# Down products of batches 5 and 6 moved into the attention's first two batches, their rope additions given to POOL, and the last three batches' part writes spread

## The diff under test

- The down products of batches 5 and 6 leave the first stage. Their hidden layers are kept in `h_kept`. Each of the four places of attention batches 0 and 1 that `PROJ` names, and that carried nothing there before, gets one tile (12 matmuls of 128 columns). ACT takes each tile out by a Tanh and a Copy of 128x128, in place of one Silu of 128x512 per batch, and POOL makes the gate from both by a product and a sum.
- The rope additions of batches 5 and 6 go from DVE to POOL; ACT waits for POOL's result before it makes the high parts.
- The early row-maximum tile 5 moves from batch 5's places to batch 4's third, and batch 5 keeps two tiles.
- The 27 part writes of batches 5 to 7 are interleaved with the attention's DMA work, where 18 were (of batches 6 and 7).
- The bias gates of batches 5, 6 and 7 are moved to attention steps (1,1), (2,1) and (3,0). POOL has four attention batches written out instead of two. `low_parts` of batches 5 and 6 keep their order beside the new additions.

```diff
--- before.py
+++ after.py
@@ -28,10 +28,15 @@
 PREPARED = 12
 
 
-EARLY = {3: (0, 1, 2), 4: (3, 4), 5: (5, 6, 7), 6: (8, 9)}
+EARLY = {3: (0, 1, 2), 4: (3, 4, 5), 5: (6, 7), 6: (8, 9)}
+
+
+KEPT = (5, 6)
+
+LATE_GATES = 4
 
 WRITE_BATCHES = 5
-LAST_WRITES = (0, 0, 0, 2, 4, 6, 6, 8, 9, 11, 11, 12, 13, 15, 15, 16, 17, 18)
+LAST_WRITES = (6, 8, 9, 11, 13, 15, 15, 17, 18, 20, 20, 21, 22, 24, 24, 25, 26, 27)
 
 LAST_DOWN = ((0, 1), (2,), (3,), ())
 
@@ -139,6 +144,12 @@
         ffn_at = S + 6 * HID
         sg, hT = (pt_flat[:, ffn_at + i * HC * S:ffn_at + (i + 1) * HC * S].rearrange("p (c s) -> p c s", c=HC)
                   for i in range(2))
+
+
+        h_kept, tangent = sb("h_kept", [P, len(KEPT), HC, S]), sb("tangent", [P, len(KEPT), TB, D])
+
+        def hidden_of(b):
+            return h_kept[:, KEPT.index(b), :, :] if isinstance(b, int) and b in KEPT else hT
 
         low = [ctx.enter_context(nc.psum_tensor(f"bank{i}", [P, S], fp32)) for i in range(3)]
         m_ps = [ctx.enter_context(nc.psum_tensor(f"m_ps{i}", [P, ROW_TILES, S], fp32)) for i in range(2)]
@@ -167,6 +178,7 @@
             sem("shift_chain"), sem("msp_ready"), sem("mt_done"), sem("mt_copied"))
         outer_out, last_product, last_gate = sem("outer_out"), sem("last_product"), sem("last_gate")
         last_roped, last_rest = sem("last_roped"), sem("last_rest")
+        late_down, late_out, late_product, late_gate = sem("late_down"), sem("late_out"), sem("late_product"), sem("late_gate")
         bg_ready, x_biased = sem("bg_ready"), sem("x_biased")
         sg_last, last_ready = sem("sg_last"), sem("last_ready")
         staged, moved, inverted, r_staged, spread, divided = (
@@ -232,7 +244,7 @@
                 return exists(b, g)
             if kind == "shift":
                 return not (isinstance(b, int) and b < 0) and exists(b, g + 1)
-            return not isinstance(b, int) or 2 <= b < B or b == B and g == 0
+            return not isinstance(b, int) or 0 <= b < B or b == B and g == 0
 
         def emptied(b, item):
 
@@ -241,6 +253,8 @@
                 return exp_done, b * (TILES * NG) + TILES * g + k + 1
             if kind == "shift":
                 return mt_copied, b * NG + g + 2
+            if isinstance(b, int) and b < len(KEPT):
+                return late_out, b * TB + PROJ.index((g, k)) + 1
             return s_ready, (b - 2) * TB + PROJ.index((g, k)) + 1
 
         def wait_free(eng, b, kind, g, k=0):
@@ -334,8 +348,8 @@
 
                 for i in range(first, last):
                     if i % 9 == 0:
-                        parts_there(B - 2 + i // 9)
-                    write_part(B - 2 + i // 9, i % 9 // 3, i % 3)
+                        parts_there(B - 3 + i // 9)
+                    write_part(B - 3 + i // 9, i % 9 // 3, i % 3)
 
             def load_aug(b, g):
                 if not exists(b, g):
@@ -418,8 +432,9 @@
                 load_aug(0, g)
             with sp.Fori(1, B - 3) as b:
                 write_parts(b)
+            write_last_parts(0, 3)
             shift_rows(0, 0)
-            write_parts(B - 3)
+            write_last_parts(3, LAST_WRITES[0])
             attention_steps(sp, step, WRITE_BATCHES)
             store(B - 2)
             sp.wait_ge(last_ready, 1)
@@ -512,11 +527,13 @@
                     divide(b - 1)
                 if g == 2 and (not isinstance(b, int) or 2 <= b < B) or g == 0 and isinstance(b, int) and b == B:
                     finish(b - 2)
-                if isinstance(b, int) and (b, g) in ((0, 3), (1, 1)):
-                    bias_gate(B - 2 + b)
+                if isinstance(b, int) and (b, g) in ((0, 3), (2, 0)):
+                    make_late_gate(b // 2)
+                if isinstance(b, int) and (b, g) in ((1, 1), (2, 1), (3, 0)):
+                    bias_gate(B - 4 + b)
 
                 if isinstance(b, int) and (b, g) == (0, 0):
-                    last_rope()
+                    add_rope(B - 1)
                 if isinstance(b, int) and (b, g) == (0, 1):
                     low_parts(B - 2)
                 if isinstance(b, int) and (b, g) == (0, 2):
@@ -527,9 +544,9 @@
                     low_parts(B - 1)
 
 
-            def last_rope():
-                pool.wait_ge(turned, 2 * B)
-                pool.wait_ge(rest_ready, B - 1)
+            def add_rope(b):
+                pool.wait_ge(turned, 2 * b + 2)
+                pool.wait_ge(rest_ready, b)
                 nc.gpsimd.tensor_tensor(roped[:, :, :], ropc[:, :, :], rops[:, :, :], ALU.add).then_inc(last_roped, 1)
 
             def last_rest_of():
@@ -544,6 +561,13 @@
                 pool.wait_ge(last_product, 1)
                 nc.gpsimd.tensor_tensor(gate_all[:, NT - TB:NT, :].rearrange("p t d -> p (t d)"), FT[:, :], SU[:, :],
                                         ALU.add).then_inc(last_gate, 1)
+
+            def make_late_gate(i):
+                pool.wait_ge(late_out, TB * (i + 1))
+                t, half = tangent[:, i, :, :], gate_all[:, TB * KEPT[i]:TB * KEPT[i] + TB, :]
+                nc.gpsimd.tensor_tensor(t, t, half, ALU.mult).then_inc(late_product, 1)
+                pool.wait_ge(late_product, i + 1)
+                nc.gpsimd.tensor_tensor(half, half, t, ALU.add).then_inc(late_gate, 1)
 
             def divide(b):
                 wait(pool, spread, b * 16 + 16)
@@ -557,13 +581,15 @@
                 nc.gpsimd.tensor_tensor(sS[:, :, :], sS[:, :, :], gate_all[:, bass.ds(b * TB, TB), :],
                                         ALU.mult).then_inc(sg_ready, 1)
                 wait(pool, sg_ready, b + 1)
-                pool.wait_ge(x_biased, B)
+                wait(pool, x_biased, b + 1 if isinstance(b, int) else B)
                 nc.gpsimd.tensor_tensor(fo[:, :, :], sS[:, :, :], x_all[:, bass.ds(b * TB, TB), :],
                                         ALU.add).then_inc(f_ready, 1)
 
             def bias_gate(b):
                 if isinstance(b, int) and b == B - 1:
                     pool.wait_ge(last_gate, 1)
+                elif isinstance(b, int) and b in KEPT:
+                    pool.wait_ge(late_gate, KEPT.index(b) + 1)
                 else:
                     wait(pool, g_stored, b + 1)
                 wait(pool, x_biased, b)
@@ -595,10 +621,11 @@
             shift_parts(0, 0)
             bias_gate(B - 4)
             low_parts(B - 4)
-            bias_gate(B - 3)
+            add_rope(B - 3)
             low_parts(B - 3)
+            add_rope(B - 2)
             shift_parts(0, 1)
-            attention_steps(pool, step)
+            attention_steps(pool, step, LATE_GATES)
 
 
         @block.scalar
@@ -640,8 +667,8 @@
                 nc.scalar.activation(sg[:, c, :], gate_at[c], ACT.Silu).then_inc(sg_stored, 1)
 
             def high_parts(b):
-                if isinstance(b, int) and b == B - 1:
-                    act.wait_ge(last_roped, 1)
+                if isinstance(b, int) and b >= KEPT[0]:
+                    act.wait_ge(last_roped, b - KEPT[0] + 1)
                 else:
                     wait(act, roped_ready, b + 1)
                 wait(act, parts_written, (b - 1) * 144)
@@ -673,7 +700,7 @@
                     deviation(1, 2, 2)
                 elif isinstance(b, int) and b < 3:
                     deviation(2 * b, (4, B)[b - 1], b + 2)
-                if not first:
+                if not first and not (isinstance(b, int) and b - 1 in KEPT):
                     outer_gate(b - 1)
                 gate(b, 0)
                 if final:
@@ -698,16 +725,24 @@
             batch(1, False)
             batch(2, False)
             act.wait_ge(norm_set, 4)
-            with act.Fori(3, B - 1) as b:
+            with act.Fori(3, KEPT[0] + 1) as b:
                 batch(b, False)
+            batch(B - 2, False)
             batch(B - 1, False, True)
 
 
             def take_last_down():
 
-                act.wait_ge(down_done, B)
+                act.wait_ge(down_done, B - len(KEPT))
                 for dst, function in ((FT, ACT.Tanh), (SU, ACT.Copy)):
                     nc.scalar.activation(dst[:, :], bank[O_BANK][:, :], function, scale=0.5).then_inc(outer_out, 1)
+
+            def take_late_down(i, u, src):
+
+                act.wait_ge(late_down, i * TB + u + 1)
+                nc.scalar.activation(tangent[:, i, u, :], src[:, u * P:(u + 1) * P], ACT.Tanh, scale=0.5)
+                nc.scalar.activation(gate_all[:, TB * KEPT[i] + u, :], src[:, u * P:(u + 1) * P], ACT.Copy,
+                                     scale=0.5).then_inc(late_out, 1)
 
             def copy_projected(b, u, src):
                 wait(act, proj_done, b * TB + u + 1)
@@ -721,7 +756,7 @@
                 else:
                     wait(act, staged, b * 32 + 16 * half)
                 if isinstance(b, int) and b == 0 and half == 0:
-                    act.wait_ge(last_roped, 1)
+                    act.wait_ge(last_roped, 1 + len(KEPT))
```

(36 more changed lines are left out.)

## The computation

```python
# x (8, 512, 128) f32, w_qkv (128, 384), w_proj (128, 128), b_proj (128,),
# w_gate, w_up (384, 128) int32, w_down (128, 384) int32; SCALE = 1/127; 16 heads of 8
xn = layernorm(x)                       # eps 1e-5
# s = attention(xn)
Q, K, V = split(xn @ w_qkv);  Q, K = rope(Q), rope(K)
attn = softmax(causal(Q @ K.T * 8 ** -0.5))
s = (attn @ V).reshape(B, S, 128) @ w_proj + b_proj
# g = silu(ffn(xn)), weights dequantised by SCALE
h = silu(xn @ wg.T) * (xn @ wu.T)
g = silu(h @ wd.T)
return x + s * g
```

## Baseline

| | |
|---|---|
| median of 3 runs | 323.55 us (323.47 to 324.41) |
| the profiled execution's own time | 322.9 us |
| its span | 321.1 us |
| PE / PEld busy | 305.1 us (95%) / 164.2 us (51%) |
| DVE busy | 268.6 us (84%) |
| ACT busy | 250.6 us (78%) |
| POOL busy | 191.3 us (60%) |
| granted TensorE clock | 0.999 |
| DMA | 39.79 MB, mean 124 GB/s |

### Its profile

The page is one execution under the profiler, slowest core; times in us unless marked ns, Lnnn a source line. Parts: engine busy times, 40 slices in busy tenths (PEclk is TensorE's granted clock), DMA queues, the critical chain, the costliest instruction groups (busy, mean ns, idle before and its releaser), DMA issues.

```text
span 321.1 us, 10726 instructions
## 1 busy us (share of the span) xinstructions
PE 305.1 (95%) x3463; PEld 164.2 (51%) x3463; DVE 268.6 (84%) x369; ACT 250.6 (78%) x504; POOL 191.3 (60%) x369
## 2 busy tenths in 40 slices
PE   5999999999899999999999999999999999999872
PEld 5577566366375654435454455445444545544331
DVE  4989858699887999999999999999999999997002
ACT  2677874555546799999889899999999999999931
POOL 5313463336521389989855856864875785685733
PEclk9999999999999999999999999999999999999999
DMA  7900659547613524545455653643443254142112
GB/s 216 270 9 0 174 158 216 132 110 197 163 35 84 145 73 127 154 114 139 150 160 119 193 155 92 178 136 89 128 154 90 89 150 134 57 152 73 40 35 65
DMA packets 40019, 39.79 MB, mean 124 GB/s; under 512 B 7942, under 2 KB 29878, under 8 KB 39990
## 3 DMA queue, kind: packets, MB, share of 16 engines
q1 hardware_dynamic: 39846, 39.36, 44.7%
q10 hardware_dynamic: 144, 0.07, 0.1%
HBM read 20.43 MB, written 18.58 MB: 121 GB/s over the span
## 4 chain that ended last, share of the span: by engine, by line
PE 81%; DVE 5%; DMA 3%; issue 3%; ACT 3%; SPq 3%; POOL 2%; POOLq 0%; DVEq 0%
PE o_ps L1093 21%; PE bank L1050 12%; PE m_ps L1073 12%; PE m_ps L1069 5%; PE bank L994 5%; PE m_ps L1020 4%; PE m_ps L1013 4%; PE m_ps L1030 2%; PE o_ps L1020 2%; PE m_ps L1028 2%; PE bank L1037 2%; ACT PT L742 2%; PE bank L1117 2%; PE bank L1013 1%; SPq L349 1%
## 5 line engine op out<-in xcount | busy, mean ns | idle before, releaser
L742 ACT ACTIVATE PT<-bank 128x512 f32<-128x512 f32 x320 | 167.2, 602 | 11.7 <-PE bank L1050 9.6
L508 POOL TENSOR_SCALAR_AFFINE_SELECT PT<-PT 128x512 f32<-128x512 f32 x128 | 79.3, 635 | 41.6 <-ACT PT L742 41.6
L1050 PE MATMUL bank<-QA,KA 51*128 51x384 bf16 (+3 forms) x512 | 97.5, 298 | 1.2 <-ACT PT L742 0.7
L1093 PE MATMUL o_ps<-PT,Vb 128*32 128x512 f32 (+3 forms) x1024 | 88.4, 441 | 0.2 <-issue 0.2
L850 DVE TENSOR_REDUCE rmax<-m_ps 128x2 f32<-128x1024 f32 x64 | 75.6, 1220 | 5.9 <-PE m_ps L1073 5.4
L1073 PE MATMUL m_ps<-KA,QA 48*128 48x384 bf16 (+3 forms) x512 | 75.8, 296 | 0.0
L852 DVE TENSOR_REDUCE rmax<-m_ps 128x2 f32<-128x768 f32 x64 | 61.0, 954 | 5.4 <-PE m_ps L1073 4.7
L1050 PEld LDWEIGHTS bank<-QA,KA 51*128 51x128 bf16 x512 | 39.2, 94 | 37.7 <-ACT PT L742 25.6
L1069 PE MATMUL m_ps<-fall,pick 64*128 64x128 bf16 (+1 forms) x640 | 56.7, 208 | 1.6 <-DVE rmax L850 0.8
L1069 PEld LDWEIGHTS m_ps<-fall,pick 64*128 64x128 bf16 x640 | 28.5, 94 | 23.7 <-issue 10.8
L460 POOL TENSOR_TENSOR parts<-rest,parts 128x1024 bf16<-128x1024 f32 (+1 forms) x8 | 18.8, 2345 | 34.3 <-ACT parts L655 34.3
(11 more groups left out here) (106 smaller groups left out, 386.4 us busy)
## 6 DMA issues: line engine op xcount, KB each, us to landing
QA<-scratch SPq DMA_DIRECT2D x64, 96.0 KB, 2.7
KA<-scratch SPq DMA_DIRECT2D x64, 96.0 KB, 2.7
stage<-ropc SPq DMA_DIRECT2D x14, 256.0 KB, 2.1
scratch<-parts SPq DMA_DIRECT2D x8, 384.0 KB, 3.9
scratch<-parts SPq DMA_DIRECT2D x16, 192.0 KB, 3.8
scratch<-parts SPq DMA_DIRECT2D x24, 128.0 KB, 2.5
scratch<-parts SPq DMA_DIRECT2D x8, 256.0 KB, 3.6
FT<-stage SPq DMA_DIRECT2D x7, 256.0 KB, 3.5
```

The costliest lines, as they stand in the source:

```text
L508: nc.gpsimd.affine_select(out=blk, in_=blk, compare_op=ALU.is_ge, fill=0.0, base=0, pattern=[[0, GH], [1, P]], channel_multiplier=-1).then ...
L742: nc.scalar.activation(dst, src, ACT.Exp, scale=SCALE).then_inc(exp_done, 1)
L1050: last = nc.tensor.matmul(at("exp", g, k)[:, col:col + S - P * j], KA[at_row:at_row + rows, g, h // 2, P * j:P * (j + 1)], QA[at_row:at_ro ...
L1093: last = nc.tensor.matmul(bank[O_BANK][32 * c:32 * c + 32, P * j:S], Vb[:, j, half, c, gl, :], PT[:, gg % 2, c, KEY_COL[j]:KEY_COL[j] + S ...
```

## Forecast, written ahead of the run

It saw PE nearly always busy in the first stage, DVE holding batch 5 to 6, and PE, ACT and POOL nearly full in the attention. 323.55 - 2.0 + 4.2 = 325.75 us; predicted 325.6, range 322.0 to 328.0.

## On the chip

Change in run time: +1.0%.

The changed kernel takes 328.28 us (median of 12 runs, 325.76 to 330.39) against 324.94 us (12 runs) for the kernel before: a ratio of 1.0105, 95% interval 1.008 to 1.013, so about 3.4 us slower. Its profiled execution took 328.5 us with a span of 326.7 us and a mean granted clock of 0.986. One of the twelve, 325.76 us, had a mean clock of 1.00. The profiled execution of the kernel before, at 322.9 us, was quicker than each of its twelve timed runs (323.47 to 325.68), so that the two profiled spans lie 5.6 us apart where the medians lie 3.3 apart.

The account below looks back on a forecast made before the run.

Parts of the forecast that it names:

- the first stage would end 2 us earlier: End of the first stage, with the down products of batches 5 and 6 moved out: 2 us earlier, 1 to 3.5.
- the attention would take 4.2 us more: Attention batches 0 and 1, where the moved matmuls return: 4.2 us longer, 3 to 5.5.
- The direction: Whole kernel: chance 0.64 slower by over 0.3%, 0.14 within 0.3%, 0.22 faster by over 0.3%.
- would cost batch 5 about 1.7 us: Batch 5: the third early tile, now in batch 4's set behind another rope addition, costs about 1.7 us.
- the removed products would give 0.9 us: Batch 6 without down products: gate products start about 0.9 us earlier, when ACT's turned input arrives.
- the addition on POOL with the third tile gone 2 us more: Batch 6: rope addition on POOL and no third early tile gain 2 us more.
- Again 0.9 us was forecast as a gain: Batch 7 without down products: gate products can start about 0.9 us earlier, as in batch 6.
- the rest of the 2.7 us: Batches 6 and 7: of 2.7 us of PE's path removed, PE idles for what the 0.9 us leaves.
- ACT's sixteen takeouts: Attention batches 0 and 1: sixteen 128x128 outputs add 4 to 4.6 us to ACT.
- TensorE's 5.4 us of products: Attention batches 0 and 1: PE gets 5.4 us more from the moved products, overlapping ACT's added work.
- the spacing of 0.25 us: ACT in attention batches 0 and 1: some 0.25 us behind each takeout, beside 0.29 us for the takeout.
- The gapless rows of ACT: Attention before the change: ACT runs exponentials back to back, seven in 3.76 us, busy 9.66 of 10 us.

## Afterwards

### Why the prediction was wrong

It forecast that the first stage would end 2 us earlier, that the attention would take 4.2 us more, and that the time would come to 325.6 us, at most 328.0. The kernel takes 328.28 us, 1.0105 of the kernel before. The direction was right, the size was not.

**The main cause of the loss** is the price of the down products in the attention. Two batches' worth, eight tiles, lengthen the first two attention batches by 4.89 us: with all late work left out they take 57.69 us from the first exponential on, with it 62.58 (58.04 with the products put back into the first stage). Their removal from the first stage gives nothing in return: with the products put back into it and everything else kept, the attention began at 103.14 us of the span, without them at 103.47, and the whole kernel took 322.99 us against 323.99 for the kernel before (ratio 0.9959, 0.9933 to 0.9985). Without the fall of the clock that is told below, 1.1 to 1.5 us would have come back: in two executions that didn't have it the attention began at 102.06 and 101.67. Moving the products thus turned a 0.4% gain into a 1.05% loss.

**What was right: batches 5 and 6.** It was forecast that a third early tile, put in behind a rope addition on DVE, would cost batch 5 about 1.7 us; it cost 1.79 (12.44 to 14.23 us). For batch 6 it was forecast that the removed products would give 0.9 us, since the turned input comes late from ACT, and the addition on POOL with the third tile gone 2 us more. Measured are 0.94 and 2.0 us, the batch going from 14.15 to 11.21 in all and taking 12.15 with the products put back.

**What was wrong: batch 7.** Again 0.9 us was forecast as a gain, with PE idle for the rest of the 2.7 us. What the idle time would do to the granted clock was left out. PE waited 2.11 us for a row maximum, the clock then stood at 0.5 until about 96 us, and the batch took 13.12 us, 1.15 more than before. With nine idle products in that wait the clock stayed at 1.00, the batch took 11.47 us and the attention began at 102.06. It doesn't hang on that one execution: in the three profiled executions with a fallen clock the batch took 13.12, 13.12 and 13.16 us, in two without a fall, one of them without any idle products, 11.47 and 11.46. So at full clock the products' absence is worth 11.97 - 11.47 = 0.5 us in batch 7, and the fall of the clock takes 13.12 - 11.47 = 1.65 us away. This is the term that failed: the first stage was to give 2 us, 1 at least, and it gave none. Both levels of the clock stand behind one and the same wait: 0.50 in the changed kernel, and 1.00, after 2.10 us, in the execution that leaves out one of ACT's two takeouts of each late tile. The Trainium skill says in "TensorE: Matmul & The Clock Gate", "What's actually happening", that a gate passes half of the clock pulses or all of them, and that the point of the change varies from run to run. The traces agree: behind waits of the same length the fall began at about 92.6, 93 and 94 us, and once there was none.

**What was wrong: the attention's price and who sets it.** It was put at 4.2 us, near ACT's sixteen takeouts (4 to 4.6 us), with TensorE's 5.4 us of products alongside. Measured are 5.12 us for the stretch, 62.58 for 57.46. The range of 3 to 5.5 held it, but the reasoning behind the figure did not: with half of the takeouts left out, the stretch took 62.30 us for 62.58, so ACT's part is small. With two thirds of the products left out it took 60.43, so those 3.6 us of products were worth 2.15. By proportion all products are 3.2 us, an estimate, and about 1.7 of the 4.89 us don't go with the products. What they are isn't shown. PE's rows hold such a part: a whole tile holds its next row back by 0.86 us and a tile with one product of three by 0.43, so about 0.2 us of each tile, 1.7 us over the eight, is there whatever the number of products, an estimate. But by these rows the eight tiles would cost 6.9 us, so 2 us of them are hidden, and which 2 isn't shown either. The weight load before a tile waits for nothing new: it stands 0.62 us until an exponential ends, and in the kernel before, the weight load in that place (121.68 us) stood the same 0.62 us. Weight loads of score tiles behind it stood 1.4 us in all until ACT had copied a late tile out. The takeouts were also priced too high: the two of the tile at 122.58 us hold ACT for 0.33 us, which makes 2.6 us over the eight, an estimate, where 4 to 4.6 were reckoned. No run shows the spacing of 0.25 us in that sum; the two follow each other by 0.17. The gapless rows of ACT before the change were read as ACT being the limit; they showed only that ACT kept up. What part POOL's product and sum for the gates have in the price wasn't tried.

**The level.** The forecast started from 323.55 us, the median of three runs. Over twelve, the kernel before is at 324.94. Of the 328.28 - 325.6 = 2.7 us of the miss, 1.4 come from that. The other 1.3 are the two steps above: the medians put 3.3 us on the change where 2.05 were forecast. (The terms forecast add up to 325.75 us; the 325.6 has no term for its 0.15 less.) The profiled spans, from which the steps were read, make the difference 5.6 us, because the kernel before was caught at 322.9 us, under its twelve runs; what slows those isn't known. The range ended at 328.0 us, while the changed kernel's own runs spread from 325.76 to 330.39.

### What to carry to other kernels

Before work is taken out of a stretch, ask what PE will wait for there: products that fill a wait for DVE cost little, and here taking 2.7 us of them out of a batch gave 0.5 us in one and 0.94 us in another. A new wait can halve the clock for what follows, as the one of 2.1 us did here in three of four profiled executions; a few idle products of the same length, which ended with the wait, kept it up, and twice as many kept it up but made the attention start later than without any (103.99 for 103.47 us). The gain of a bundle such as this one is found by putting its parts back one at a time: here the rope additions on POOL with the new early tiles and writes alone were faster by 0.4%, and the moved products, the larger part of the diff, made the loss.

### What the runs showed of the hardware

The granted clock after one and the same wait isn't fixed. Behind 2.11 us it fell to 0.5 in the profiled executions of the changed kernel (from about 92.6 to 96 us), of the one without late work (about 94 to 97.5) and of the one with a third of each late tile's products (about 93 to 96.5), and behind 2.10 us it did not fall in the one with one takeout of each late tile. Between the changed kernel and the last, the attention's start moves by 103.47 - 101.67 = 1.8 us, and the changed kernel's one run with a mean clock of 1.00 took 325.76 us where the others took 327.77 to 330.39. Of the 36 runs of these four kernels two have a mean clock above 0.995; of the 10 runs with idle products in the wait six do.

The tail shows the same spread. With the down products put back, the last copy of attention sums began at 311.93 us, where the kernel before had it at 312.10, but its span is 322.1 us for 321.1, and its clock was at 0.50 from 316 us to the end, where the kernel before had 1.00 from 316 to 318:

```profile
316.00:318.00 2.00, 1.78 (x32) 1.22 (x28) 0.10 (x1) 0.00 (x0) 0.00 (x0) 0.50 0.44 131
```

The rope addition on DVE takes 1.21 us at 53.04 in the changed kernel and 3.13 at 66.50, where POOL's subtraction over f32 tiles of the same size runs beside it (2.14 us from 66.41); at 53.04 it is POOL's that is stretched, to 3.14 us:

```profile
53.04 1.21 DVE L925 TENSOR_TENSOR roped<-ropc,rops 128x1024 f32<-128x1024 f32 x1
53.09 3.14 POOL L475 TENSOR_TENSOR parts<-rest,parts 128x1024 f32 x1 [6.05 <-ACT parts L682]
...
66.41 2.14 POOL L475 TENSOR_TENSOR parts<-rest,parts 128x1024 f32 x1 [7.52 <-ACT parts L682]
...
66.50 3.13 DVE L925 TENSOR_TENSOR roped<-ropc,rops 128x1024 f32<-128x1024 f32 x1
```

Whichever starts first runs at its own pace, and the other one stands until it has ended. The Trainium skill says so in "SBUF — State Buffer", "SBUF: two separate sides": the pair of ports that VectorE and GpSimd share goes to whoever starts first, for the whole instruction, and a VectorE operation with two inputs in SBUF contends for it with a GpSimd operation that reads SBUF. This case's rows agree. So an addition moved from DVE to POOL can take more than 1.2 us off DVE's chain: in batch 6 of the kernel before, it was 3.01.
